# Attention's output kept with its columns on partitions: rows and denominators through DRAM instead of transposes on TensorE

### What is the reference?

```python
# b=2, s=1024, hidden 512, 32 query heads, 8 key/value heads, head size 16, 8 experts, 2 of them chosen
def attention(x, Wq, Wk, Wv, Wo):
    q = (x @ Wq).reshape(b, s, 32, 16).transpose(0, 2, 1, 3)
    k, v = ...                                     # the same with 8 heads
    q, k = rope(q), rope(k)
    scores = einsum('bkgqd,bkmd->bkgqm', q.reshape(b, 8, 4, s, 16), k) / sqrt(16)
    attn = softmax(where(causal, scores, -inf))
    out = einsum('bkgqm,bkmd->bkgqd', attn, v)
    return out.reshape(b, 32, s, 16).transpose(0, 2, 1, 3).reshape(b, s, 512) @ Wo

def experts(x, W_gate, b_gate, W_e, b_e):
    _, top_idx = top_k(x @ W_gate + b_gate, 2)
    y_all = relu(einsum('bsd,edh->bseh', x, W_e) + b_e)
    return take_along_axis(y_all, top_idx[..., None], axis=2).mean(axis=2)

x = layernorm(x + attention(x, Wq, Wk, Wv, Wo))
x = layernorm(x + experts(x, W_gate, b_gate, W_e, b_e))
```

### Which lines change?

`ot`, copied to `o_sb`, is now stored to DRAM (`o_parts`) for each unit and half. In a later unit the eight rows of denominators of a unit are loaded as 128x32 (`few`), inverted by VectorE in place and stored back (`inverse`); one unit later the 16 output rows of each of the eight head and half pairs are loaded onto 128 partitions straight into the place in `attn` that the projection takes as its stationary operand, the inverses are loaded repeated over 16 partitions each (`den`), and VectorE multiplies them (`job`). A unit's output thus passes through three later units. The last three units' work of this kind falls into the projection stage, the multiplications for them after the routing of tiles 0, 2 and 3. TensorE no longer turns anything between attention and projection, and ScalarE no longer gathers or copies it. SyncE issues the added transfers between its former ones. The loads of the experts' weights are reordered, and in the expert stage ScalarE takes a combined tile's square root one tile later, ahead of that tile's relu. The diff is cut to its core.

```diff
@@ -107,9 +107,9 @@
 
 
 PLAN_STEPS = [".A..B.W.", "A...WB...", "A.BW.", "A.B.W.", "A.B...", "A.B.WW.",
-              "A..B.W.", "AB....W.", "A.B..WW", "A...B", "A..B.", "AWW.B"]
-
-PLACES = {4: ("mt", 1), 27: ("mt", 0), 37: ("ot", 1), 38: ("ot", 0)}
+              "A..B.W.", "AB....W.", "A.B..WW", "A..B", "A.B.", "AWW.B"]
+
+PLACES = {4: ("mt", 1), 27: ("mt", 0)}
 
 
...
@@ -142,16 +142,17 @@
 
 SEQ = bank_uses(MX, PLACES)
 PLAN = body_plan(PLAN_STEPS, SEQ, True)
-SEQ_LAST = [("mt", 1), ("ot", 1), ("ot", 0)]
-PLAN_LAST = body_plan(["A.BW", "A.BW", "ABW", "ABW", "ABW", "ABW", "ABW."] + ["ABW"] * 5, SEQ_LAST, False)
+SEQ_LAST = [("mt", 1)]
+PLAN_LAST = body_plan(["A.BW"] + ["ABW"] * 11, SEQ_LAST, False)
 PRO = bank_uses(MX, {len(MAXUSES[0]) + 3: ("mt", 0)})
 NUSE, NPRO = len(SEQ), len(PRO)
-assert NUSE % SMB == 0
-
-OT_AT = [SEQ.index(("ot", half)) for half in range(2)]
+JOBS = UNITS
+
+
+NEEDS = {0: QT, QT: JOBS - 1, QT + 4: JOBS}
+
 MT_AT = [SEQ.index(("mt", half)) for half in range(2)]
 MX_END = [SEQ.index(("mx", half, len(MAXUSES[half]) - 1)) for half in range(2)]
-LAST_OT = SEQ_LAST.index(("ot", 1))
...
@@ -249,10 +250,12 @@
         k_parts = nc.dram_tensor("k_parts", [3, UNITS, 2, HALF, S], BF16, kind="Internal").ap()
 
         routed = nc.dram_tensor("routed", [E * REG, D], F32, kind="Internal").ap()
+        o_parts = nc.dram_tensor("o_parts", [2 * UNITS, G, 32, CH], F32, kind="Internal").ap()
+        inverse = nc.dram_tensor("inverse", [JOBS, 2 * G, CH], F32, kind="Internal").ap()
         experts_out = nc.dram_tensor("experts_out", [TILES * P, D], F32, kind="Internal").ap()
 
 
-        attn = sb("attn", [P, (UNITS + 1) * CH + P * 4], F32)
+        attn = sb("attn", [P, UNITS * CH + 1024], F32)
...
@@ -283,7 +286,10 @@
         identb = sb("identb", [P, P], BF16)
         mask = sb("mask", [P, G, P], BF16)
         o_sb = sb("o_sb", [P, 2, CH], F32)
-        rden = sb("rden", [P, 2, 16], F32)
+        den = sb("den", [P, RING, CH], F32)
+        few = sb("few", [P, RING, 2 * G * CH // P], F32)
+        job_at = sb("job_at", [1, JOBS], I32)
+        store_at = sb("store_at", [1, UNITS], I32)
         pmax = sb("pmax", [P, 16, 2], F32)
         nmax = sb("nmax", [P, 2, 16], F32)
...
@@ -532,21 +538,70 @@
                 sp.wait_ge(stored[p], stores_of(NPIECE // 4))
             sp.wait_ge(v_kept, NCHUNK + 2)
 
-            def unit(n, r, load):
+            def store_out_rows(n, half):
+
+                sp.wait_ge(o_kept, n * 2 + half + 1 + 2)
+                sp.sem_inc(alone, 1)
+                at = sp.value_load(store_at[0:1, bass.ds(n, 1)], min_val=0, max_val=2 * UNITS - 3)
+                sp.dma_start(o_parts[bass.ds(at + 2 * half, 1)].rearrange("u g c t -> (u g c) t"), o_sb[:, half]
+                             ).then_inc(o_stored[half], 16)
+
+            def load_few(n, i, r):
+
+                for half in range(2):
+                    sp.wait_ge(o_stored[half], n * 16 + 16)
+                sp.sem_inc(alone, 1)
+                rows = o_parts[bass.ds(i * 2, 2)].rearrange("u g c t -> (u g) c t")
+                sp.dma_start(few[:, r], rows[:, DH, :]).then_inc(few_loaded[r], 16)
+
+            def store_inverse(i, r):
+
+                sp.wait_ge(few_turned, i + 1)
+                sp.sem_inc(alone, 1)
+                sp.dma_start(inverse[bass.ds(i, 1)].rearrange("u g t -> (u g) t"), few[:, r]).then_inc(inverse_stored[r], 16)
+
+            def load_job(i, r, round):
+
+                sp.wait_ge(inverse_stored[r], round * 16 + 16)
+                sp.sem_inc(alone, 1)
+                at = sp.value_load(job_at[0:1, bass.ds(i, 1)], min_val=0, max_val=(UNITS - 1) * CH)
+                rows = o_parts[bass.ds(i * 2, 2)].rearrange("u g c t -> (u g) c t")
+                sp.dma_start(attn[:, bass.ds(at, CH)], rows[:, 0:DH]).then_inc(job_loaded[r], 16)
+                src = inverse[bass.ds(i, 1)].rearrange("u g t -> (u g) t").unsqueeze(1).to_broadcast([2 * G, DH, CH])
+                sp.dma_start(den[:, r], src).then_inc(job_loaded[r], 16)
+
+            def unit(n, r, round, load, static=3):
                 base = NPRO + n * NUSE
+                if static > 0:
+                    store_out_rows(n - 1, 1)
+                if static > 2:
+                    store_inverse(n - 3, r)
                 max_rows(n, r, 1, base + MT_AT[1])
                 if load:
                     sp.wait_ge(pv_done, n * NSTEP + NPROB)
                     load_unit(n + 2, (r + 2) % RING)
+                if static > 2:
+                    load_job(n - 3, r, round - 1)
+                if static > 1:
+                    load_few(n, n - 2, (r + 1) % RING)
+                store_out_rows(n, 0)
                 max_rows(n + 1, (r + 1) % RING, 0, base + MT_AT[0])
 
-            with sp.Fori(0, 4) as i:
+            for n in range(RING):
+                unit(n, n, 0, True, n)
+            with sp.Fori(1, 4) as i:
                 for k in range(RING):
-                    unit(i * RING + k, k, True)
-            unit(12, 0, True)
-            unit(13, 1, True)
-            unit(14, 2, False)
-            max_rows(UNITS - 1, 0, 1, NPRO + (UNITS - 1) * NUSE + LAST_MT)
+                    unit(i * RING + k, k, i, True)
+            unit(12, 0, 4, True)
+            unit(13, 1, 4, True)
+            unit(14, 2, 4, False)
+            n = UNITS - 1
+            store_out_rows(n - 1, 1)
+            store_inverse(n - 3, 0)
+            max_rows(n, 0, 1, NPRO + n * NUSE + LAST_MT)
+            load_job(n - 3, 0, 4)
+            load_few(n, n - 2, 1)
+            store_out_rows(n, 0)
 
             def load_resid(t, par, first=False):
                 if not first:
@@ -555,31 +610,48 @@
 
             for par in range(2):
                 load_resid(par, par, first=True)
-            sp.wait_ge(attn_done, 1)
+            store_out_rows(UNITS - 1, 1)
+            store_inverse(UNITS - 3, 1)
+            load_few(UNITS, UNITS - 2, 2)
+            load_few(UNITS, UNITS - 1, 0)
+            load_job(UNITS - 3, 1, 4)
+            sp.wait_ge(pv_done, UNITS * NSTEP + NPROB)
 
             def load_expert(e):
                 dst = arena[:, bass.ds(e * (KC * D), KC * D)].rearrange("p (k n) -> p k n", k=KC)
                 src = we[bass.ds(e, 1)].rearrange("e (k p) n -> p (e k) n", p=P)
                 sp.dma_start(dst, src).then_inc(we_loaded, 16)
 
-            load_expert(0)
-            def load_pair(i):
-                load_expert(i)
+            def load_resids(i):
                 for par in range(2):
                     load_resid(i * 2 + par, par)
+
+            def load_pair(i):
+                load_expert(i + 1)
+                load_resids(i)
 
             def load_biases(i):
                 src = be[bass.ds(i * 2, 2)].rearrange("(a e) n -> a (e n)", a=1).to_broadcast([P, 2 * D])
                 sp.dma_start(be_sb[:, bass.ds(i * (2 * D), 2 * D)], src).then_inc(we_loaded, 16)
 
-            with sp.Fori(1, 5) as i:
+            load_expert(0)
+            load_expert(1)
+            load_resids(1)
+            for i, r in ((UNITS - 2, 2), (UNITS - 1, 0)):
+                store_inverse(i, r)
+            load_expert(2)
+            for i, r, round in ((UNITS - 2, 2, 4), (UNITS - 1, 0, 5)):
+                load_job(i, r, round)
+            with sp.Fori(2, 5) as i:
                 load_pair(i)
 
-            sp.wait_ge(a_ready, QT)
+            sp.wait_ge(y_ready, QT)
             load_biases(0)
-            with sp.Fori(5, NT // 2) as i:
+            with sp.Fori(5, E - 1) as i:
                 load_pair(i)
                 load_biases(i - 4)
+            load_resids(E - 1)
+            load_biases(E - 1 - 4)
 
...
@@ -597,7 +669,7 @@
                 sp.dma_start(out[t * P:(t + 1) * P, :], y_out[t % YB]).then_inc(y_stored[t % YB], 16)
 
             sp.wait_ge(tab_ready, 1)
-            sp.wait_ge(a_ready, NT)
+            sp.wait_ge(y_ready, QT + 4)
             sp.wait_ge(sent[0], 32 * QT)
             for k in range(AHEAD):
...
@@ -842,45 +916,27 @@
                     nc.scalar.activation(probs_at[s % NPROB][:, 2 * hp:2 * hp + 2, 0:w], st[:, 2 * hp:2 * hp + 2, 0:w],
                                          ACT.Exp, scale=SCALE).then_inc(exp_done, 1)
 
-            def gather_attn(t, par):
-
-
-                start = CH + (t // QT) * (HKV * CH) + (t % QT) * 64 if isinstance(t, int) else (
-                    CH + (t // QT) * (HKV * CH - QT * 64) + t * 64)
-                src = attn[:, bass.ds(start, HKV * CH)].rearrange("p (j c) -> p j c", c=CH)
-                nc.scalar.activation(a_tok[:, par].rearrange("p (j c) -> p j c", c=64), src[:, :, 0:64], ACT.Copy
-                                     ).then_inc(a_ready, 1)
-
-            def unit(n, out_at, ahead):
+            def unit(n, ahead):
                 for s in range(2, NSTEP):
                     weights(n, s)
                     if s == 6:
                         act.wait_ge(pv_done, n * NSTEP + 4 + NPROB)
```

(152 more changed lines are left out.)

### What did one profiled run look like?

How to read it: one execution, slowest core, us unless ns; L and a number is a source line. 1 busy time by engine, 2 the same in 40 slices (tenths; PEclk the granted TensorE clock), 3 DMA queues, 4 the chain that set the end, 5 groups by cost and what they waited for, 6 DMA issues and landing times.

```text
span 838.4 us, 16979 instructions
## 1 busy us (share of the span) xinstructions
PE 789.4 (94%) x4706; PEld 385.3 (46%) x4738; DVE 584.9 (70%) x1198; ACT 424.3 (51%) x650; POOL 233.1 (28%) x432
## 2 busy tenths in 40 slices
PE   6999989999999999999999999988999889999990
PEld 2545634344344434444443444433887444444440
DVE  3659868888888888888888888840578562112666
ACT  0322246665676667567666657765554323233231
POOL 3334221222123122212312221221165500006363
PEclk9999969999999999999999999997999899999996
DMA  9755221220331133022202302001689674548987
GB/s 330 250 126 125 94 65 28 56 56 2 54 54 36 19 54 54 5 50 54 47 8 54 54 16 39 1 27 32 195 301 368 237 273 131 146 128 234 283 229 205
DMA packets 54455, 94.76 MB, mean 113 GB/s; under 512 B 9168, under 2 KB 21968, under 8 KB 54416
## 3 DMA queue, kind: packets, MB, share of 16 engines
q1 hardware_dynamic: 42720, 67.28, 30.2%
q0 software_dynamic: 6080, 16.78, 7.2%
q10 hardware_dynamic: 5616, 10.23, 3.2%
HBM read 59.00 MB, written 32.77 MB: 109 GB/s over the span
## 4 chain that ended last, share of the span: by engine, by line
PE 79%; DVE 9%; issue 4%; DMA 3%; DVEq 2%; ACT 1%; SPq 0%; POOL 0%; POOLq 0%; ACTq 0%
PE ot L1412 17%; PE sm L1373 16%; PE st L1396 16%; PE st L1521 11%; PE st L1327 5%; PE st L1476 4%; PE sm L1371 3%; PE sm L1384 2%; DVEq L1248 2%; PE ot L1327 1%; DVE stat L1067 1%; DVE early L1278 1%; DMA x_res<-x 1%; DVE early L1251 1%; DVE pmax L1010 1%
## 5 line engine op out<-in xcount | busy, mean ns | idle before, releaser
L1010 DVE TENSOR_REDUCE pmax<-sm 128x1 f32<-128x512 f32 (+3 forms) x432 | 268.5, 666 | 55.8 <-PE sm L1373 55.4
L842 ACT ACTIVATE arena<-st 128x1024 f32<-128x1024 f32 (+2 forms) x288 | 240.1, 881 | 90.4 <-PE st L1396 85.3
L1373 PE MATMUL sm<-k_ring,arena 96*128 96x512 bf16 (+3 forms) x768 | 207.7, 330 | 2.0 <-issue 0.3
L1396 PE MATMUL st<-arena,k_ring 99*128 99x512 bf16 (+3 forms) x768 | 186.1, 331 | 3.7 <-ACT arena L842 3.4
L1521 PE MATMUL st<-arena,early 128*128 x312 | 143.8, 604 | 5.3 <-ACT early L902 4.5
L1412 PE MATMUL ot<-arena,v_ring 128*32 128x512 f32 (+2 forms) x1152 | 128.5, 538 | 1.7 <-ACT o_sb L834 1.7
L708 POOL TENSOR_SCALAR_AFFINE_SELECT arena<-arena 128x512 f32<-128x512 f32 x96 | 60.5, 638 | 235.1 <-ACT arena L842 235.0
L1008 DVE TENSOR_REDUCE nmax<-sm 128x1 f32<-128x384 f32 (+3 forms) x176 | 101.7, 635 | 8.1 <-PE sm L1373 5.2
L1373 PEld LDWEIGHTS sm<-k_ring,arena 96*128 96x128 bf16 x768 | 72.9, 98 | 74.8 <-DVE pmax L1010 29.9
L1396 PEld LDWEIGHTS st<-arena,k_ring 99*128 99x128 bf16 x768 | 64.3, 98 | 70.3 <-issue 26.9
L842 ACT ACTIVATE early<-st 128x256 f32<-128x256 f32 (+1 forms) x96 | 55.8, 605 | 71.9 <-PE st L1396 71.9
(11 more groups left out here) (182 smaller groups left out, 699.1 us busy)
## 6 DMA issues: line engine op xcount, KB each, us to landing
attn<-routed SPq DMA_DIRECT2D x39, 256.0 KB, 3.2
experts_out<-early ACTq DMA_DIRECT2D x39, 256.0 KB, 3.4
arena<-we SPq DMA_DIRECT2D x8, 1024.0 KB, 8.0
arena<-q_parts SPq DMA_DIRECT2D x16, 384.0 KB, 4.4
attn<-xT SPq DMA_DIRECT2D x4, 1024.0 KB, 9.4
arena<-q_parts SPq DMA_DIRECT2D x16, 256.0 KB, 4.3
x_res<-x SPq DMA_DIRECT2D x16, 256.0 KB, 4.5
q_parts<-early SPq DMA_DIRECT2D x24, 128.0 KB, 2.2
```

The costliest lines, as they stand in the source:

```text
L842: nc.scalar.activation(probs_at[s % NPROB][:, 2 * hp:2 * hp + 2, 0:w], st[:, 2 * hp:2 * hp + 2, 0:w], ACT.Exp, scale=SCALE).then_inc(exp_d ...
L1010: return nc.vector.tensor_reduce(dst, src, AX.X, ALU.max)
L1373: ins = nc.tensor.matmul(sm[:, par, col:col + w], q_ring[0:ROWS, r, q_col(h, qt * P):q_col(h, qt * P) + P], k_ring[0:ROWS, r, k0:k0 + w], ...
L1396: ins = nc.tensor.matmul(st[:, h, 0:CH - c0], k_ring[0:MROW + 3, r, kb * P:(kb + 1) * P], q_ring[0:MROW + 3, r, q_col(h, half * CH) + c0:q ...
```

### What were the times without the change?

| what | us |
|---|---|
| median of 3 runs | 843.32 (841.43 to 843.53) |
| the profiled execution's own time | 840.17 |
| span in the profile | 838.4 |
| TensorE matmul busy | 789.4 (94%) |
| VectorE busy | 584.9 (70%) |
| ScalarE busy | 424.3 (51%) |
| GpSimd busy | 233.1 (28%) |

### What did the forecast say?

TensorE was taken to bound the kernel where the change acts, with the DMA engines also full in the projection stretch. Gains of 15 us in attention and 3 us net in projection sum to 18 us, giving 825 us, range 813 to 839.

### What happened to the run time?

The kernel now needs 3.2% more time.

The kernel after takes 867.32 us (median of 4 runs, 865.48 to 869.77), the kernel before beside it 842.38 us (837.8 to 843.53). The ratio is 1.032, with a 95% interval of 1.028 to 1.037: slower by 25 us. The profiled span went from 838.4 to 863.7 us.

A forecast was written before the change was run, and what follows sets the result against it.

The forecast's parts named there:

- Removing 132 transposes, 19.9 us, gives 1.0 us for each unit: Attention units: TensorE loses the output's transposes, 15 units holding 18 us; 1.0 of 1.2 us per unit counted, 15 us.
- VectorE comes out slightly lighter, with about 1 us in one piece at each unit's end: Attention units: VectorE loses 14.0 us of scaling and 8.2 us of reciprocals, regains 16 products and 16 small reciprocals.
- a share of 85%: Attention units: VectorE's busy share, given with the score banks as reason to count 1.0 of 1.2 us per unit.
- The projection stage gains 5 us, as the pitch falls towards VectorE's chain, and 2 us at its start: Projection stage: time per tile falls from about 4.0 towards some 3.7 us, worth up to 5 us; start 2 us earlier.
- Against this stand the last three units' products, which queue behind weights of 1024 KB; 3 us of net gain: Projection stage: store, load, store back and load queue behind weights, 8.0 us each, and residual loads; 3 us net gain.
- The strongest way to slower: Transfers stall VectorE 12 us in tiles 2 and 3, row maxima delayed, freed time unused: 852 us; slower 0.09.
- SyncE's longer list delays the row maxima by a microsecond in every unit: Attention units: SyncE's longer ordered list holds up the row maxima by a microsecond per unit, within the 852 us case.

### Why was the prediction wrong: the gain was not there, and two orders cost more?

The forecast was 825 us, faster, with 9% for slower; measured were 867.32 us, 25 us over the kernel before. The main cause of the outcome is work put at the tightest point of an engine's ordered list, in two places. In eleven attention units VectorE's new work, an address load, a product and a reciprocal between one unit's last maxima and the next unit's first, made each unit 1.2 us longer (+13.2 us), and in the projection stage the last three units' trip through DRAM, in SyncE's list ahead of the weights and residual rows, made it 10.9 us longer. With VectorE's new work moved from the unit's end to a place where VectorE was idle, and nothing else changed, the kernel took 851.2 us and the attention ended at 581.4 us, against 581.05 before. With the last three units' trip omitted and the issues back in the former order, it took 851.6 us and the stage 71.7 us, against 84.3 after and 73.4 before. The two were not put together in one kernel.

**Removing 132 transposes, 19.9 us, gives 1.0 us for each unit.** This step failed twice. First, the size: 19.9 us is the time that their modelled spans cover, 0.60 us for each four, and it overlaps the spans of the next instructions. What removing them can give is the distance from one start to the next. Before, in a unit's end:

```profile
317.06 0.38 PE L1373 MATMUL sm<-k_ring,arena 96*128 96x512 bf16 x1
317.28 0.60 PE L1384 MATMUL sm<-ident,o_sb 128*128 128x128 f32 x4
317.72 0.71 PE L1396 MATMUL st<-arena,k_ring 99*128 99x128 bf16 x4
318.27 0.60 PE L1384 MATMUL sm<-ident,o_sb 128*128 128x128 f32 x4
318.70 0.22 PE L1371 MATMUL sm<-mask,identb 128*128 128x128 bf16 x1
```

The first four transposes take from 317.28 to 317.72, the second from 318.27 to 318.70: 0.87 us for eight, not 1.2. Second, the wait behind them: before, TensorE was busy for 99.4% of the attention stretch from 130 to 330 us, but ScalarE and VectorE stood close behind it. With VectorE's new work left out of the units altogether, a unit took 29.23 us, against 29.13 before. In that kernel TensorE waits for an exponential (0.2 us in each of ten units) and for VectorE's first maxima (2.3 us in ten units); its idle time in eleven units rose from 2.2 to 6.7 us, 0.4 us for each, which is about half of the 0.87. Its busy time fell by only 0.3 us for each; the rest is not accounted for. With the work moved, 2.6 us in ten units went to the row maxima's DMA. What the removal gives where nothing is put in its place shows in units 1 and 2 of after: 28.7 us against 29.1, so 0.4 us each and not 1.0. Unit 3 was 0.1 us longer than before.

**VectorE comes out slightly lighter, with about 1 us in one piece at each unit's end.** The busy time was right: 0.69 us for the product and 0.35 for the reciprocal, and VectorE's busy time in a unit fell from 24.7 to 24.5 us. The step that failed is that a share of 85% leaves room for it, wherever it stands. The piece stands where VectorE has just drained a unit's banks and TensorE fills three with the next unit's first maxima in about a microsecond and a third (325.91 to 327.24 us), and each of those costs VectorE more (0.57 us) than TensorE. Before, the divisions did not stand there but 2 to 4 us earlier in the unit. At the border there is no slack, and the piece is longer than its busy time: the address load ahead of it adds 0.77 us of idle. With a fixed address, in one run, the unit fell by 0.83 us, from 30.34 to 29.51. Elsewhere in the same unit VectorE has 0.82 and 1.19 us of idle close together, and there the piece was free.

**The projection stage gains 5 us, as the pitch falls towards VectorE's chain, and 2 us at its start.** The start came as said and better: the first sum came 3.8 us after the attention's last copy instead of 8.1. The pitch did not fall: tiles 5 to 15 took 43.7 us after and 43.5 before, 4.4 us each in both. The prediction knew that VectorE's own chain was next, but put the pitch at 4.0 us and the chain at 3.7. In tiles 5 to 15 VectorE's chain is itself the 4.4 us: TensorE already waited for it before, and after it only waits more. With the last units' trip omitted no pitch was gained either: of 4.2 us at the first tile 1.7 were left at the last, though 4.2 us of waits for residual rows are in that. The waits of TensorE for VectorE's choice of experts, before (611 to 655 us), and after (636 to 680 us):

```profile
PE sm L1485 <- DVE chosen L1125: 1.8, 4, 1.0
```

```profile
PE sm L1524 <- DVE chosen L1176: 4.1, 7, 1.1
```

**Against this stand the last three units' products, which queue behind weights of 1024 KB; 3 us of net gain.** This step failed by its size and by the wait that it names. The queueing was seen, but its price and its path were wrong. Against gains of 5 and 2 us, a net gain of 3 leaves 4 us for it; omitting the trip, and the issues back in the former order, gave 12.6 us. The strongest way to slower named 12 us for tiles 2 and 3, but as VectorE waiting for its products. The trace says otherwise: in the stage of after, VectorE waits 2.8 us for the last units' inverses but 11.4 us for residual rows, which carry nothing of the change:

```profile
DVE z L1146 <- DMA x_res<-x: 11.4, 3, 5.7
...
DVE attn L1096 <- DMA den<-inverse: 2.8, 2, 2.3
```

SyncE's list shows why. First, it reaches the first two experts' weights late, 7.6 us behind ScalarE's last copy of `ot` (594.74 us), where it reached them 2.2 us behind it before (581.05 us). Ahead of them now stand the last unit's output and the steps of three units' trip. Before, then after:

```profile
583.26 1.48 SPq L563 DMA_DIRECT2D arena<-we  x2
```

```profile
602.29 1.00 SPq L623 DMA_DIRECT2D arena<-we  x2
```

Then, in after (its DMA issues and its wait, which is total, times, longest):

```profile
603.33 2.40 SPq L609 DMA_DIRECT2D x_res<-x  x2
605.85 0.87 SPq L561 DMA_DIRECT2D inverse<-few  x2
606.78 0.74 SPq L623 DMA_DIRECT2D arena<-we  x1
616.14 0.70 SPq L569 DMA_DIRECT2D attn<-o_parts  x1
...
621.23 0.98 SPq L609 DMA_DIRECT2D x_res<-x  x2
```

```profile
SPq L566 <- DMA inverse<-few: 7.7, 1, 7.7
```

The residual rows of tiles 2 and 3 are issued at 603.33 behind two experts' weights and are there at 614.4, for which VectorE waits 5.6 us. The same two weights stand ahead of these rows before and in the kernel with the trip omitted (issued 1.8 us behind the last copy), where tile 2 waited nothing and 1.9 us. With the weights issued behind these rows, tile 2 waited nothing either. So this wait takes both: the trip ahead of the weights in SyncE's list, and the weights ahead of the rows. The 16 KB of inverses go out at 605.85 behind the same weights, and SyncE stands 7.7 us for them before it may load the rows, so that the residual rows of tiles 4 and 5, whose buffers were free sooner (tile 4's once the sum of tile 2 was made, at 615.1), go out at 621.23 and hold VectorE for another 5.7 us. The landing of an inverse took 1.6 us in the median and 9.4 us at most. With ScalarE issuing that chain, tile 4's wait went and the stage took 79.4 us; with the weights issued behind the chain, tile 2 came 6 us earlier, but tile 4 still waited (6.6 us) and tile 10 waited 4.3 us, and the stage took 83.4. The Trainium skill, DMA: Bandwidth & Descriptors, section "Queues, rings and completion order", says that each DMA engine takes the descriptors of one ring in their order; this case's landings agree (9.1 and 9.4 us for the two inverses behind weights, against 1.6 us in the median).

**SyncE's longer list delays the row maxima by a microsecond in every unit** (part of the way to slower): not seen at that size. With all the added transfers kept and VectorE's work left out, the units were at 29.23 us, 0.1 over before. A trace of it may be there: TensorE waits once, in unit 3, 0.7 us for the row maxima's DMA in the kernel after, where it did not before, and 2.6 us in ten units in the kernel with the work moved. That way to slower also does not add up to its own 852 us: 12 us and a microsecond for each of 15 units on 843 make 870. That this is close to the measured 867 is luck, as the units lost their time to VectorE's work.

What stays open: each of the two partly mended kernels still had the other's loss, 9 to 11 us over the kernel before, and no kernel with both was run. The 1.4 us ahead of the first unit and the 0.7 us behind the stage were not followed up; all figures of units, stages and waits come from one profiled execution of each kernel. Nor is it settled how the stage's 12.6 us split between the weights issued late, SyncE's wait for the inverses, the changed order of issues and the lower granted clock (0.90 over the stage, against 0.98 before and with the trip omitted), as the two experiments on it moved later waits too.

### What carries over to other kernels?

A busy engine's removed instructions are worth at most the distance between starts, and only up to the next engine's lead: look at how long each neighbour is idle just there, not at its share over the stage. New work for an engine of 81% load can be free or cost its full length by its place in the list, so put it where that engine waits for the bottleneck, and count its register loads. A dependent round trip through DRAM that one issuing engine carries in order among large loads can cost most in the unrelated loads stuck behind it: here 11.4 us of waiting for residual rows against 2.8 us for the round trip's own data.

### What did the runs show of the hardware?

- Four 128x128 f32 transposes took 0.44 us from the first's start to the next instruction's, though the profile gives 273 ns for each.
- The load of one address into a register of VectorE, in front of an instruction with that address, left the engine idle for 0.77 us. With a fixed address that idle time was gone and a unit was 0.83 us shorter (one run). Put where the engine was idle anyway, the load cost nothing.
- A 16 KB store took 1.6 us to land in the median, and the last two took 9.1 and 9.4 us with two loads of 1024 KB and two of 256 KB issued ahead of them by the same engine within 4 us. Issued by ScalarE, with three loads of 1024 KB and two of 256 KB issued by SyncE in the 4 us before, the two took 6.0 and 6.3 us.
